# Moving the attention-score matmuls to the head of TensorE's step in a software-pipelined macaron block

## The chip, the cores and the metric

The kernel runs on one NeuronCore of a Trainium2 chip. The metric is the device time of one execution in microseconds: the median of three runs before the change is 2121.16 us (2119.69 to 2121.58). Five engines work in parallel, each through its own instructions in order: TensorE (PE in the rows), VectorE (DVE), ScalarE (ACT), GpSimd (POOL) and SyncE (SP, which here issues all the transfers). They hold each other up through semaphores.

## The reference

The input is 8 x 512 x 512 float32, that is 4096 tokens of 512 features, taken through three layers:

```python
x = x + 0.5 * ffn(_layernorm(x), w_gate_up, w_proj)        # "A"
x = x + attn(_layernorm(x), Wq, Wk, Wv, Wo)                # "B"
x = x + 0.5 * ffn(_layernorm(x), w_gate_up, w_proj)        # "C"

# attn: 32 heads of 16, blocks of 128 tokens; a query block sees its own block and the one before
scores = jnp.einsum('bhnrd,bhncd->bhnrc', qb, kw) * scale
scores = jnp.where(valid, scores, finfo.min); probs = jax.nn.softmax(scores, axis=-1)
out = jnp.einsum('bhnrc,bhncd->bhnrd', probs, vw) ... @ Wo.T

# ffn: ternary weights per group of 64; 512 -> 2 x 2048 -> 512
gate, up = split(x @ tern(w_gate_up).T);  h = silu(gate) * up
return rms_norm(h) @ tern(w_proj).T
```

## The kernel before

The 4096 tokens are 32 blocks of 128. After a head in which the weights are quantised and transposed (to about 150 us) one loop over small *steps* runs, and every engine walks the same list of steps (`step_of(step)`), each in an order that is written out by hand. A block enters the loop every 8 steps. A *step k* below is a step whose number is k modulo 8. In each step TensorE has, in this order:

- `up(..., 0, ps_g)` and `up(..., 1, ps_u)`: gate and up products of a 512-wide chunk of the hidden layer, 32 matmuls each (L919). Steps 0 to 3 are the four chunks of layer A, steps 4 to 7 those of layer C of an older block.
- `down(...)`: the chunk of the step before, times `w_proj` (L964, 4 matmuls with `h_hi`, 4 with `h_lo`).
- `scores(b, g)` of group g of 4 heads (L953). There are eight groups to a block. **They belong to the next step**: `group_at(step + 1, SCORES)`.
- `prob_v(b, g)`, probabilities times values, of the group whose scores were made two steps earlier (L976, into `ps_o`).
- a small matmul that sums squares (L936, steps 4 and 0), and one projection of 12 matmuls (L942, into `ps_m`): Q in step 0, K in step 1, V in step 3, the output projection O in step 7.

VectorE has in each step: `masked_max` (L773, four heads: mask added, row maxima; it reads `ps_s`, the scores of this step), `exp_bias` (L834), in steps 1, 2 and 4 the low part of Q, K or V (L751, named `q`, `k`, `v`), the low part of the probabilities of the group before (L747 `prob`), in even steps `normalise_o` (L783 to L788, which ends with `o_norm`), `gated` (L756), `hidden` (L762), in some steps a residual sum and layer-norm statistics (L800, L867, L738), and last the low part of the hidden chunk (L747 `h_lo`), for which ScalarE must first have made the high part (`h_hi`, L521).

The waits on which the steps below rest:

- `masked_max` waits for `p_s`, which TensorE raises at the third and the fourth of the four score matmuls.
- `scores` waits for `d_mx`: VectorE must have read the scores of the group before, since `ps_s` is one buffer.
- `prob_v` of an even step waits for `d_on`, which `normalise_o` **of the same step** raises, as `ps_o` holds 8 heads; VectorE comes to it after this step's `masked_max`.
- `up` of a step waits for `d_gate` and `d_h` of the step before (`ps_g` and `ps_u` have been read).

ScalarE makes the tanh of the gate (L525), the exponentials (L618, after `d_bias`), `h_hi`, the squares (L635) and the high part of the probabilities (L641). GpSimd adds squares up (L492 to L499), makes the powers and normalised inputs (L451, L455) and their low part (L460, `xh`). The probabilities are transposed by transfers that SyncE issues. For the first of the four blocks of a sequence (block number divisible by 4: 8 of the 32) there is no block before it, so scores have 128 columns instead of 256 and everything that follows them is half as wide; the 24 others have 256.

Of the kernel before, what the change touches and what calls it, by code (L numbers as in the profile page):

```python
# [24 lines left out]
def macaron(nc, x, Wq, Wk, Wv, Wo, w_gate_up, w_proj, out):  # L25
# [42 lines left out]
    SCORES = 12  # L68
# [8 lines left out]
    with ExitStack() as ctx:  # L77
# [6 lines left out]
        def sem(name):  # L84
            return ctx.enter_context(nc.semaphore(name))
# [113 lines left out]
        a_lo = sem("a_lo")  # L199
# [24 lines left out]
        d_mx = sem("d_mx")  # L224
# [19 lines left out]
        t_q, t_k, t_o = sem("t_q"), sem("t_k"), sem("t_o")  # L244
# [5 lines left out]
        def need(eng, s, n):  # L250
            if n > 0:
                eng.wait_ge(s, n)
# [6 lines left out]
        def group_at(step, offset):  # L259

            n = step - offset
            return (n // 8, n % 8) if 0 <= n < 8 * NB else (None, None)

        def groups_by(step, offset):

            return min(max(step - offset + 1, 0), 8 * NB)

        def ffn_at(step):

            b, c = divmod(step - UP_A, 8)  # L270
            if c < 4 and 0 <= b < NB:
                return "A", b, c
            b, c = divmod(step - UP_C, 8)
            if c < 4 and 0 <= b < NB:
                return "C", b, c
            return None, None, None

        def ffn_before(step):

            for t in range(step - 1, UP_A - 1, -1):  # L280
                if ffn_at(t)[0]:
                    return ffn_at(t)
            return None, None, None
# [47 lines left out]
        def first_half(b):  # L331

            return 0 if b % BPS else 1
# [577 lines left out]
        def _(pe):  # L911
# [34 lines left out]
            def scores(b, g):  # L946
                place = b % BPS
                keys = slice(place - 1, place + 1) if place else slice(0, 1)
                for pair in range(2):
                    for o in range(2):  # L950
                        rows = slice(64 * o, 64 * o + 3 * DK)
                        at = o * CH + pair * 2 * P
                        t = pe.matmul(ps_s[:, at + P * first_half(b):at + 2 * P],  # L953
                                      qt[rows, b % QRING, 2 * g + pair, :],
                                      kt[rows, 2 * g + pair, keys, :].rearrange("p a b -> p (a b)"),
                                      start=True, stop=True)
                        if pair:
                            t.then_inc(p_s, 1)
# [41 lines left out]

            def step_of(step):

                s, b, c = ffn_at(step)
                sb_, bb, cb = ffn_before(step)
                first = s == "A" and b == 0
# [15 lines left out]
                s, b, c = ffn_at(step - 1)  # L1021
                if s:
                    if c == 0:
                        need(pe, d_x1 if s == "A" else d_x3, b)
                    down(s, b, c, step)


                b, g = group_at(step + 1, SCORES)
                if b is not None:
                    if step + 1 == SCORES:  # L1030
                        pe.wait_ge(a_lo, 8)
                    need(pe, d_mx, 2 * groups_by(step, SCORES))
                    if g == 0:
                        pe.wait_ge(t_q, 16 * (b + 1))
                        pe.wait_ge(t_k, 16 * (b + 1))
                    scores(b, g)


                b, g = group_at(step, PV)
# [14 lines left out]
                b = block_at(step, SQ_C)  # L1054
# [4 lines left out]
                b = block_at(step, SQ_A)  # L1059
# [7 lines left out]
                b = block_at(step, Q_AT)  # L1067
# [8 lines left out]
                b = block_at(step, K_AT)  # L1076
# [6 lines left out]
                b = block_at(step, V_AT)  # L1083
# [6 lines left out]
                b = block_at(step, WO_AT)  # L1090
# [8 lines left out]
            for step in range(STEPS):  # L1099
                step_of(step)  # L1100
# [18 lines left out]
```

## Time and profile before

| | |
|---|---|
| median of three runs | 2121.16 us |
| the profiled execution's own time | 2121.16 us |
| its span in the trace | 2119.4 us |
| PE busy | 1957.4 us, 92% |
| DVE busy | 1720.2 us, 81% |
| ACT busy | 1390.4 us, 66% |
| POOL busy | 806.2 us, 38% |
| mean granted TensorE clock | 0.966 |

The span is 1.8 us shorter than the profiled execution's time. Busy times are shares of the whole span. The head of the kernel, up to about 260 us, and its last 140 us look different from the middle, so the shares say less than a window does. In the middle the steps follow a fixed pattern: one without a projection is 6.13 us long on TensorE (gate products start at 1010.35 and at 1016.48), one with a projection about 8.7 us, and a block's eight steps take 59.9 us (1003.99 to 1063.87). In a row of the timeline the first number is the start in us, the second the length of the group in us, then engine, line, operation, output<-input, shape and count; in brackets stands how long the engine had been idle before it and what ended that.

### The profile page before, as it was taken

What the parts mean: (1) busy time and instruction counts of PE and PEld (TensorE: products, weight loads), DVE (VectorE), ACT (ScalarE), POOL (GpSimd) and SP (SyncE); (2) the same over time, 40 slices, a digit from 0 to 9 for tenths busy, and PEclk for the clock granted to TensorE, in tenths of its full rate; (3) what the DMA queues carried; (4) which work ended last, traced back from release to release, by engine and by line L of the source; (5) the groups of instructions that cost most, each with busy time, mean ns of one, the idle gap of its engine ahead of it and who ended that gap; (6) DMA issues with size and microseconds to landing.
All of it is one profiled execution on the core that took longest, in us unless ns stands there. A gap on an engine that the chain in (4) does not pass through costs nothing. (4 is left out here: it accounts for less than half of the span.)

```text
span 2119.4 us, 61838 instructions
## 1 busy us (share of the span) xinstructions
PE 1957.4 (92%) x24960; PEld 1424.2 (67%) x24960; DVE 1720.2 (81%) x4411; ACT 1390.4 (66%) x2341; POOL 806.2 (38%) x689
## 2 busy tenths in 40 slices
PE   2448799999999999999999999999999999999777
PEld 2426577777777777777777777777777777777465
DVE  7975788878887888878887888878887888878773
ACT  7834676766776666666776676666676676666662
POOL 1022244444444444434444444434344444433222
PEclk9668899999999999999999999999999999999889
DMA  4222566657675666656656576647665575646651
GB/s 161 92 94 55 101 108 116 114 87 121 103 112 100 102 117 116 112 88 121 105 107 104 98 119 117 109 89 120 112 106 100 97 126 113 109 87 116 115 101 21
DMA packets 759837, 222.15 MB, mean 105 GB/s; under 512 B 744704, under 2 KB 744704, under 8 KB 759040
## 3 DMA queue, kind: packets, MB, share of 16 engines
q1 hardware_dynamic: 759552, 218.20, 58.2%
q8 instruction: 197, 3.23, 0.6%
q14 instruction: 88, 0.72, 0.1%
HBM read 25.17 MB, written 8.39 MB: 16 GB/s over the span
## 5 line engine op out<-in xcount | busy, mean ns | idle before, releaser
L618 ACT ACTIVATE masked<-masked,exp_bias,exp_scale 128x256 f32<-128x256 f32 (+1 forms) x1024 | 501.7, 562 | 40.2 <-DVE exp_bias L834 40.1
L773 DVE CUSTOM_DVE_ANT_0 masked<-ps_s,mask 128x256 f32<-128x256 f32 (+1 forms) x1024 | 337.2, 385 | 0.5 <-DVE prob L747 0.4
L747 DVE TENSOR_TENSOR prob<-masked,prob 128x1024 f16<-128x1024 f32 (+1 forms) x256 | 308.6, 1206 | 8.1 <-ACT prob L641 7.8
L521 ACT ACTIVATE h_hi<-hid 128x512 f16<-128x512 f32 x256 | 160.7, 628 | 222.1 <-DVE hid L762 208.4
L747 DVE TENSOR_TENSOR h_lo<-hid,h_hi 128x512 f16<-128x512 f32 x256 | 199.1, 778 | 112.7 <-ACT h_hi L521 109.9
L492 POOL TENSOR_TENSOR acc_A<-acc_A,sq 128x512 f32<-128x512 f32 x96 | 127.0, 1322 | 428.4 <-ACT sq L635 421.1
L492 POOL TENSOR_TENSOR acc_C<-acc_C,sq 128x512 f32<-128x512 f32 x96 | 122.5, 1276 | 383.6 <-ACT sq L635 383.6
L919 PEld LDWEIGHTS ps_g<-xt_A,wgu_t 128*128 128x128 bf16 x4096 | 246.5, 100 | 22.7 <-DMA xt_A<-xh 1.1
L525 ACT ACTIVATE hid<-ps_g 128x512 f32<-128x512 f32 x256 | 151.8, 593 | 167.3 <-PE ps_g L919 166.3
L919 PE MATMUL ps_g<-xt_C,wgu_t 128*128 128x128 f16 x4096 | 252.5, 220 | 9.2 <-DMA xt_C<-xh 9.2
L919 PE MATMUL ps_g<-xt_A,wgu_t 128*128 128x128 f16 x4096 | 259.0, 223 | 1.0 <-DMA xt_A<-xh 1.0
L919 PE MATMUL ps_u<-xt_A,wgu_t 128*128 128x128 f16 x4096 | 250.1, 219 | 0.0
L919 PE MATMUL ps_u<-xt_C,wgu_t 128*128 128x128 f16 x4096 | 249.9, 219 | 0.0
L919 PEld LDWEIGHTS ps_g<-xt_C,wgu_t 128*128 128x128 bf16 x4096 | 237.4, 99 | 17.8 <-DMA xt_C<-xh 9.4
L641 ACT ACTIVATE prob<-masked 128x1024 f16<-128x1024 f32 (+1 forms) x256 | 239.4, 935 | 0.5
L762 DVE SCALAR_TENSOR_TENSOR hid<-ps_u,h_scale_u,hid 128x512 f32<-128x512 f32 x252 | 188.9, 750 | 57.7 <-DVE hid L756 39.6
L919 PEld LDWEIGHTS ps_u<-xt_A,wgu_t 128*128 128x128 bf16 x4096 | 234.7, 98 | 0.0
L919 PEld LDWEIGHTS ps_u<-xt_C,wgu_t 128*128 128x128 bf16 x4096 | 234.5, 98 | 0.0
L756 DVE SCALAR_TENSOR_TENSOR hid<-hid,ps_g 128x512 f32<-128x512 f32 x256 | 174.1, 680 | 39.6 <-ACT hid L525 39.3
L460 POOL TENSOR_TENSOR xh<-xhat,xh 128x512 f16<-128x512 f32 x96 | 130.6, 1361 | 135.4 <-ACT xh L521 135.4
L976 PEld LDWEIGHTS ps_o<-v,pt 128*128 128x128 f16 x3584 | 107.3, 96 | 70.2 <-issue 63.8
L976 PE MATMUL ps_o<-v,pt 128*128 128x33 f16 x3584 | 132.5, 179 | 21.1 <-DVE o_norm L788 14.6
(150 smaller groups left out, 3191.2 us busy)
## 6 DMA issues: line engine op xcount, KB each, us to landing
stream<-in_L_attn_x_dram SPq DMA_DIRECT2D x32, 256.0 KB, 3.0
pt<-prob SPq DMA_TRANSPOSE x512, 3.2
out_dram<-stream SPq DMA_DIRECT2D x32, 256.0 KB, 2.8
stream<-in_L_ffn_w_gate_up_dram SPq DMA_DIRECT2D x4, 1024.0 KB, 5.4
prob<-in_L_ffn_w_gate_up_dram SPq DMA_DIRECT2D x4, 1024.0 KB, 5.3
stream<-in_L_ffn_w_proj_dram SPq DMA_DIRECT2D x2, 1024.0 KB, 4.8
prob<-in_L_ffn_w_proj_dram SPq DMA_DIRECT2D x2, 1024.0 KB, 4.8
stream<-in_L_attn_Wq_dram SPq DMA_DIRECT2D x1, 1024.0 KB, 5.5
```

The source lines that it names most:

```text
L460: pool.tensor_tensor(out=dst, in0=src, in1=hi, op=ALU.subtract).then_inc(done, 1)
L492: pool.tensor_tensor(out=acc[s][:, :], in0=acc[s][:, :], in1=sq[:, (step - 1) % 2, :], op=ALU.add).then_inc(g_acc[s], 1)
L521: act.activation(dst, src, ACT.Copy, scale=scale).then_inc(done, 1)
L525: act.activation(hid[:, step % 2, :], ps_g[:, :], ACT.Tanh, scale=0.5 * 2.0 ** -XS_LOG2).then_inc(a_tanh[s], 1)
L618: t = act.activation(p, p, ACT.Exp, bias=exp_bias[:, 4 * g + h:4 * g + h + 1], scale=exp_scale[:, 0:1])
L641: act.activation(prob_part(prob[:, g % 2, 0, :, :, :], b), prob_f32(b, g), ACT.Copy).then_inc(a_ph, 1)
L747: dve.tensor_tensor(out=dst, in0=src, in1=hi, op=ALU.subtract).then_inc(done, 1)
L756: dve.scalar_tensor_tensor(out=hid[:, step % 2, :], in0=hid[:, step % 2, :], scalar=1.0, in1=ps_g[:, :], op0=ALU.add, op1=ALU.mult).then_i ...
L762: dve.scalar_tensor_tensor(out=dst, in0=ps_u[:, :], scalar=scale, in1=hid[:, step % 2, :], op0=ALU.mult, op1=ALU.mult).then_inc(d_h[s], 1)
L773: m = dve.tensor_tensor_reduce(masked[:, g % 2, 2 * pair + o, first:2 * P], ps_s[:, o * CH + pair * 2 * P + first:o * CH + (pair + 1) * 2 ...
L919: t = pe.matmul(bank[:, j * P:(j + 1) * P], wgu_t[:, k, at:at + P], xt[s][:, part, k, :], start=(k == 0 and part == 0), stop=(k == KD - 1 ...
L976: t = pe.matmul(ps_o[:, at:at + VW], pt[:, g % 2, part, half, 2 * pair + o, :], v[:, place - 1 + half, hd, 0:VW], start=(n == 0), stop=(n ...
```

## The change

The block of code that issues `scores` moves from behind `down` in step `s - 1` to the head of step `s`. What it waits for is the same. So in TensorE's order the scores of a step are moved past what ended the step before: `prob_v`, the sum of squares and the projection.

```diff
             def step_of(step):
 
+                b, g = group_at(step, SCORES)
+                if b is not None:
+                    if step == SCORES:
+                        pe.wait_ge(a_lo, 8)
+                    need(pe, d_mx, 2 * groups_by(step - 1, SCORES))
+                    if g == 0:
+                        pe.wait_ge(t_q, 16 * (b + 1))
+                        pe.wait_ge(t_k, 16 * (b + 1))
+                    scores(b, g)
+
+
                 s, b, c = ffn_at(step)
...
                     down(s, b, c, step)
-
-
-                b, g = group_at(step + 1, SCORES)
-                if b is not None:
-                    if step + 1 == SCORES:
-                        pe.wait_ge(a_lo, 8)
-                    need(pe, d_mx, 2 * groups_by(step, SCORES))
-                    if g == 0:
-                        pe.wait_ge(t_q, 16 * (b + 1))
-                        pe.wait_ge(t_k, 16 * (b + 1))
-                    scores(b, g)
 
 
                 b, g = group_at(step, PV)
```

TensorE's order from the end of a step 3 into step 4, before. `ps_y_A` is the output of `down`, `ps_s` the scores of step 4, `ps_o` that of `prob_v`, `wv` the V projection; `ps_g` opens step 4:

```order
L964 MATMUL ps_y_A<-wp_t,h_lo 128x512 x4
L953 MATMUL ps_s<-kt,qt 128x256 x4
L976 MATMUL ps_o<-v,pt 128x33 x16
L942 MATMUL ps_m<-wv_hi,xt_B 128x512
...
L942 MATMUL ps_m<-wv_lo,xt_B 128x512
L942 MATMUL ps_m<-wv_hi,xt_B 128x512
L919 MATMUL ps_g<-xt_C,wgu_t 128x128 x32
```

and in the changed kernel:

```order
L964 MATMUL ps_y_A<-wp_t,h_lo 128x512 x4
L976 MATMUL ps_o<-v,pt 128x33 x16
L942 MATMUL ps_m<-wv_hi,xt_B 128x512
...
L942 MATMUL ps_m<-wv_lo,xt_B 128x512
L942 MATMUL ps_m<-wv_hi,xt_B 128x512
L953 MATMUL ps_s<-kt,qt 128x256 x4
L919 MATMUL ps_g<-xt_C,wgu_t 128x128 x32
```

The scores stood ahead of `prob_v` and the 12 projection matmuls and now stand behind them; the next step's gate products follow them.

TensorE's order in an even step with its waits, a step 6, before (the first of a group carries the waits):

```order
L964 MATMUL ps_y_C<-wp_t,h_lo 128x512 x3
L953 MATMUL ps_s<-kt,qt 128x256 [waits d_mx]
L953 MATMUL ps_s<-kt,qt 128x256 x3
L976 MATMUL ps_o<-v,pt 128x33 [waits d_v,d_on,t_pl0,t_ph0]
L976 MATMUL ps_o<-v,pt 128x33 x15
L919 MATMUL ps_g<-xt_C,wgu_t 128x128 [waits d_gate_C]
```

and in the changed kernel:

```order
L964 MATMUL ps_y_C<-wp_t,h_lo 128x512 x3
L976 MATMUL ps_o<-v,pt 128x33 [waits d_v,d_on,t_pl0,t_ph0]
L976 MATMUL ps_o<-v,pt 128x33 x15
L953 MATMUL ps_s<-kt,qt 128x256 [waits d_mx]
L953 MATMUL ps_s<-kt,qt 128x256 x3
L919 MATMUL ps_g<-xt_C,wgu_t 128x128 [waits d_gate_C]
```

The scores of the following step now stand behind `prob_v` and so behind its wait for `d_on`. The orders of the four other engines are the same in both kernels.

## Rows read from the trace of the kernel before

**Rows 1.** The page, busy time of each engine.
```profile
PE 1957.4 (92%) x24960; PEld 1424.2 (67%) x24960; DVE 1720.2 (81%) x4411; ACT 1390.4 (66%) x2341; POOL 806.2 (38%) x689
```

**Rows 2.** Windows, 260 to 1980 us: busy of PE, PEld, DVE, ACT, POOL, clock, DMA.
```profile
260.00:1980.00 1720.00, 1718.44 (x22384) 1248.62 (x22383) 1439.39 (x3865) 1166.85 (x2053) 721.68 (x602) 1.00 0.63 107
```

**Rows 3.** Waits, PE, total, times, longest: whole span; then 260 to 1980 us.
```profile
PE ps_s L953 <- DVE row_max L773: 19.4, 10, 4.0
...
PE ps_o L976 <- DVE o_norm L788: 0.7, 3, 0.4
```

**Rows 4.** Timeline, end of a step 3, start of step 4: PE, then ACT.
```profile
1000.67 0.39 PE L953 MATMUL ps_s<-kt,qt 48*128 48x256 f16 x4
...
1003.99 1.95 PE L919 MATMUL ps_g<-xt_C,wgu_t 128*128 128x128 f16 x32
...
1005.98 0.60 ACT L525 ACTIVATE hid<-ps_g 128x512 f32<-128x512 f32 x1 [1.12 <-PE ps_g L919]
```

**Rows 5.** Timeline, DVE, steps 4 to 6 of the same block.
```profile
1003.00 0.42 DVE L773 CUSTOM_DVE_ANT_0 masked<-ps_s,mask 128x256 f32<-128x256 f32 x1
...
1004.50 0.55 DVE L834 TENSOR_SCALAR exp_bias<-row_max,neg_exp_scale,prob_bias 128x4 f32<-128x4 f32 x1
1004.96 0.68 DVE L751 SCALAR_TENSOR_TENSOR v<-ps_m,v 128x512 f16<-128x512 f32 x1
...
1009.93 0.69 DVE L747 TENSOR_TENSOR h_lo<-hid,h_hi 128x512 f16<-128x512 f32 x1 [0.76 <-ACT h_hi L521]
...
1010.67 0.42 DVE L773 CUSTOM_DVE_ANT_0 masked<-ps_s,mask 128x256 f32<-128x256 f32 x1
...
1012.38 1.22 DVE L747 TENSOR_TENSOR prob<-masked,prob 128x1024 f16<-128x1024 f32 x1
...
1021.67 0.29 DVE L788 TENSOR_TENSOR o_norm<-o_sum,row_inv 128x128 f32<-128x128 f32 x1
```

**Rows 6.** Timeline, `prob_v` of step 6: PE there; then DVE and PE three blocks later.
```profile
1022.20 0.56 PE L976 MATMUL ps_o<-v,pt 128*128 128x33 f16 x16
...
1199.86 0.29 DVE L788 TENSOR_TENSOR o_norm<-o_sum,row_inv 128x128 f32<-128x128 f32 x1 [0.44 <-issue]
...
1200.30 0.55 PE L976 MATMUL ps_o<-v,pt 128*128 128x33 f16 x16 [0.38 <-DVE o_norm L788]
```

**Rows 7.** Timeline, step 6 of a block with 128 columns: DVE and PE.
```profile
1140.48 0.29 DVE L788 TENSOR_TENSOR o_norm<-o_sum,row_inv 128x128 f32<-128x128 f32 x1
...
1142.02 0.37 PE L976 MATMUL ps_o<-v,pt 128*128 128x33 f16 x8
```

**Rows 8.** Timeline, a step 2 from its start to `prob_v`: PE, DVE and POOL.
```profile
1049.02 1.95 PE L919 MATMUL ps_g<-xt_A,wgu_t 128*128 128x128 f16 x32
...
1050.34 0.69 DVE L751 SCALAR_TENSOR_TENSOR k<-ps_m,k 128x512 f16<-128x512 f32 x1 [2.19 <-ACT k L521]
...
1050.90 1.17 POOL L460 TENSOR_TENSOR xh<-xhat,xh 128x512 f16<-128x512 f32 x1 [3.30 <-ACT xh L521]
...
1050.94 2.20 DVE L747 TENSOR_TENSOR prob<-masked,prob 128x1024 f16<-128x1024 f32 x1
...
1053.68 0.29 DVE L788 TENSOR_TENSOR o_norm<-o_sum,row_inv 128x128 f32<-128x128 f32 x1
...
1054.74 0.57 PE L976 MATMUL ps_o<-v,pt 128*128 128x33 f16 x16
```

**Rows 9.** Timeline, PE, a step 5 and 6 where no chunk of C runs yet.
```profile
247.00 0.61 PE L953 MATMUL ps_s<-kt,qt 48*128 48x256 f16 x4 [4.02 <-DVE row_max L773]
...
249.65 0.61 PE L976 MATMUL ps_o<-v,pt 128*128 128x33 f16 x16 [2.04 <-DVE o_norm L788]
```

**Rows 10.** TensorE's clock behind idle time: a row of the timeline, two windows.
```profile
1994.31 0.38 PE L942 MATMUL ps_m<-wk_hi,xt_B 128*128 128x512 f16 x1 [1.17 <-DVE q L751]
...
1987.30:1991.30 4.00, 3.94 (x27) 2.00 (x28) 3.82 (x14) 1.13 (x2) 1.90 (x3) 0.57 0.34 66
1994.20:1997.40 3.20, 2.76 (x14) 1.11 (x15) 3.16 (x11) 2.50 (x5) 0.00 (x0) 1.00 0.70 132
```

## The prediction, made before the changed kernel ran

> **What bounds the kernel now.** I read the page's busy times first: TensorE is busy for 92% of the span and VectorE for 81% [rows 1]. The shares mix a head and a tail with the loop, so the windows come next. From 260 to 1980 us TensorE is busy for 1718.4 of 1720 us at full clock, while VectorE has 1720 - 1439 = 281 us idle [rows 2]. The view of waits says the same: TensorE waits 0.7 us in that stretch for VectorE's `o_norm`, in three places, and every wait of its scores for `row_max`, 19.4 us in all, lies outside it; the second row is of that stretch, the first of the whole span [rows 3]. So the middle is TensorE's, without a gap, and only two things can move the time there: the matmul work itself, or a new wait that stops TensorE. The change adds and removes no instruction, so the question is whether something becomes late. For that the timeline is read around a projection, from the scores forward, engine by engine.
>
> **What the change moves.** Each step's scores stay between the same `down` and the same `up`, so TensorE's work per step is the same, but VectorE gets the scores later by all that they are moved past. In steps without a projection that is `prob_v`, at most its 0.56 us [rows 6]. That costs 0.1 to 0.2 us at most: VectorE comes to `masked_max` of step 5 at 1010.67 [rows 5], some 0.3 us behind the start of TensorE's step, and in steps 3, 6 and 7 later still. Behind a projection it is some 3 us: the scores of step 4 ran at 1000.67 and now run where step 4's gate products began, at 1003.99 [rows 4].
>
> **Step 4, the term that decides.** When do the scores arrive? A switch from 512-column matmuls to the 48-row scores shows a gap of about 0.10 us beyond the pitch of the matmuls before, so they start at 1004.09. They take 0.39 us, and an engine that waits for TensorE starts 0.04 us after the end (gate products end at 1003.99 + 1.95 = 1005.94, ScalarE starts at 1005.98 [rows 4]). `masked_max` of step 4 can start at 1004.09 + 0.43 = 1004.52; before it started at 1003.00 [rows 5]. From its start to that of the instruction after `exp_bias` it is 1.71 us where nothing disturbs (1010.67 to 1012.38 [rows 5]), so V's low part starts at 1006.23 instead of 1004.96. It is 1.27 us late, and not 1.52, because before `exp_bias` took 0.55 us instead of its usual 0.3 [rows 5].
>
> Does VectorE make that up? From 1004.96 to the `o_norm` of step 6 its only idle time is 0.76 us for `h_hi` and twice 0.21 us between `gated` and `hidden`. Both are latencies of a chain that starts on VectorE itself (`hidden`, then ScalarE's `h_hi`, then `h_lo` [rows 5]) and move with it. So the whole 1.27 us arrives at step 6. There `o_norm` ended at 1021.67 + 0.29 = 1021.96 and TensorE wanted `prob_v` at 1022.20 [rows 5, 6]: 0.24 us of slack. How long TensorE needs after `o_norm` is seen three blocks later, where it did wait: 1199.86 + 0.29 = 1200.15 to 1200.30, 0.15 us [rows 6]. The new start is 1021.96 + 1.27 + 0.15 = 1023.38, **1.18 us later than 1022.20**. `prob_v` of step 6 starts at the same time after the step's begin in both orders (scores, up, down before it, or up, down, scores), so all of it is idle time of TensorE. Behind the waiting `prob_v` stand the next scores and the next gate products; nothing else can run.
>
> Where `o_norm` was already the last (as at 1200.30), the stall grows by the full 1.27. Of the 24 blocks with 256 columns one has its step 6 in the head, 23 lie in the loop. I read step 6 of each: in 12 `prob_v` starts 0.24 us behind `o_norm`, as at 1022.20, in 11 only 0.15, as at 1200.30. Sum: 12 x 1.18 + 11 x 1.27 = **28.1 us**.
>
> **Blocks with 128 columns.** In step 6 `o_norm` ends at 1140.77 and `prob_v` starts at 1142.02 [rows 7]: 1.25 - 0.15 = 1.10 us of slack, and the delay is smaller, as `masked_max` is shorter. No stall, 0 us for 8 blocks (bound: 1.27 - 1.10 = 0.2 each, 1.4 in all).
>
> **Step 2, behind the K projection.** Before, VectorE finished `masked_max` early and then idled 2.19 us for K [rows 8]. Now `masked_max` starts at 1049.02 + 0.53 = 1049.55 (1049.02 is where the projection ends and step 2's gate products start [rows 8], 0.53 the 0.10 + 0.43 from above), and K's low part at 1051.26 instead of 1050.34: 0.92 us late. If the rest followed by that, `o_norm` would end at 1053.97 + 0.92 = 1054.89 and `prob_v` start at 1055.04 instead of 1054.74 [rows 8]: a stall of 0.30 us, 23 times 6.9 us. But the low part of the probabilities took 2.20 us here against 1.22 in step 5 [rows 5, 8], and its end less 1.22 is 1051.92, close to where GpSimd's `xh` ends (1052.07). It stood behind that instruction. GpSimd's `xh` follows ScalarE and TensorE and stays; started at 1051.86 instead of 1050.94, VectorE would hardly wait, and end about 0.1 us later than before. I take 0 and keep 6.9 as the upper bound. The Trainium skill has a rule for it: SBUF — State Buffer, Who interferes with whom, says that VectorE and GpSimd share one port pair, which is locked for a whole instruction. By that rule the stall of step 2 is 0; by VectorE's delay alone it would be 0.30 us, and the sum would be 6.9 us higher. The trace's 2.20 us against 1.22 agrees with the rule.
>
> **Steps 1, 0 and the switches.** After Q and O `masked_max` is late by about 1.6 and 0.2 us. Step 1 has no `prob_v` that waits for `d_on`, and its gate products are read more than 4 us before TensorE needs the buffer. Neither costs anything. The number of switches between full-height and 48-row matmuls is the same, but one from `prob_v` to scores is not in this trace. Nearest is the 0.10 us gap in front of the scores; the new one may cost between 0.10 us less and 0.10 us more, 250 times: -25 to +25 us. I take 0, since scores behind a projection and scores behind `down` show the same gap, and one gap goes where the other comes.
>
> **Head and tail.** There TensorE waits for VectorE anyway: in one step the scores wait 4.02 us for `row_max`, and then `prob_v` waits 2.04 us for `o_norm` [rows 9]. Taking the first of these waits away only makes the second longer; the 19.4 us are no gain. Three V steps lie there, where VectorE's delay goes straight into the time: 3 x 1.27 = 3.8 us. About 1 us more I estimate for the other projections of the tail. Together **5 us**, bounds 0 and 12.
>
> **Sum.** The profiled execution: span 2119.4 + 1.8 around it = 2121.2, equal to the median of the runs. 2121.2 + 28.1 + 5 = **2154 us**, 1.6% slower.
>
> **Rivals.**
>
> *Slack absorbs it.* VectorE idles 281 us in the middle [rows 2] and the delays are 23 x 1.27 = 29 us. For it: the totals, and that TensorE and VectorE drift apart by up to a step. Against it: the idle time lies in steps 1, 2 and 4, ahead of the point where the delay arises or as latency of the chain, and not between 1004.96 and 1021.96. It would give 2121 us.
>
> *Faster.* The scores' wait for `d_mx` is never last in the new order. If the other waits in head and tail did not grow, 19.4 us [rows 3] would be won: 2121 - 19 = 2102 us. It decides if in those steps VectorE's next `masked_max` does not wait for scores behind `prob_v`. Against it are rows 9. A cheap switch from `prob_v` to scores would add up to 25 us on this side.
>
> *The stall costs clock too.* 23 stalls of 1.2 us might each lower TensorE's granted clock. In the tail it stood at 0.57 for 4.0 us behind a wait of 2.26 us, a loss of 4.0 x 0.43 = 1.7 us; 23 x 1.7 = 39 us more, 2193 us. Against it: a wait of 1.17 us, as long as the new ones, was followed by 1.00 [rows 10]. The Trainium skill, TensorE: Matmul & The Clock Gate, What's actually happening, says the slow state is the default and activity releases it, so idle time can bring it back. By that rule alone the time would be the 2193 of this rival; the second window of rows 10 speaks for a wait this short being harmless.
>
> *The change does not do what it says.* The orders show that it does, and that no other engine moves; this has no chance of its own.
>
> **How the numbers follow.** Forecast (stalls at step 6, 2135 to 2180): 0.75. Slack absorbs it: 0.09. Faster: 0.09. Clock: 0.07. Range: 2120 to 2180, which holds the forecast's case with the bounds of steps 2, the tail and half of the switches' ones, and reaches down to the case without a change. This kernel's measurement tells a difference from none at about 0.2%, 4 us. Faster: 0.09. Within 0.2%: 0.08, which is the absorbed case but for 0.01 that a few stalls remain. Slower: 0.75 + 0.07 + 0.01 = 0.83.
>
> **What would show it.** Right: in the waits of 260 to 1980 us, `ps_o` <- `o_norm` grows from 0.7 us to about 28 us in some 23 waits of 1.2 to 1.4 us, all in step 6 of blocks with 256 columns; the period of such a block grows from 59.9 to 61.1 us, that of a block with 128 columns does not; VectorE's `masked_max` of step 4 is released by TensorE about 0.5 us behind the projection; the clock stays 1.00. Wrong: TensorE busy for all of the middle again (absorbed, or only the switches count), a step without a projection that is not 6.13 us long (the switches), waits in step 2 (K), or a clock below 1 behind the stalls.

## The result and the profile after

The changed kernel takes 2159.82 us, the median of 4 runs (2157.36 to 2160.76), against 2121.37 us (2119.69 to 2122.94, 4 runs) of the kernel before beside it: a ratio of 1.0179 with a 95% interval of 1.0162 to 1.0197. It is 1.8% slower. The forecast was 2154 us, in the range of 2120 to 2180. The profiled execution took 2157.68 us with a span of 2155.9, 36.5 us more than the 2119.4 before.

The page of the changed kernel, busy times [rows 1] and the granted clock in 40 slices:

```profile
PE 1957.3 (91%) x24960; PEld 1435.5 (67%) x24960; DVE 1691.1 (78%) x4411; ACT 1391.6 (65%) x2341; POOL 803.5 (37%) x689
...
PEclk9668899999999999999999999999999999999889
```

Its windows (columns as in [rows 2]), over the stretch that answers to 260 to 1980 us, with as many steps and now 1752.4 us long, and over the 4 us behind the longest stall:

```profile
261.00:2013.40 1752.40, 1720.91 (x22380) 1261.05 (x22378) 1416.54 (x3879) 1168.11 (x2054) 718.64 (x602) 1.00 0.61 106
1038.05:1042.05 4.00, 4.00 (x77) 3.76 (x78) 2.70 (x5) 4.00 (x8) 1.30 (x2) 1.00 1.13 167
```

TensorE does the same work, 1957.3 us against 1957.4, in a longer span. The middle had 1.6 us without it; now it has 1752.40 - 1720.91 = 31.5 us, and its clock is 1.00 throughout. The waits of the changed kernel, the first row of the whole span, the others of the middle [rows 3]:

```profile
PE ps_o L976 <- DVE o_norm L788: 52.8, 31, 6.7
...
PE ps_o L976 <- DVE o_norm L788: 26.0, 24, 1.5
PE ps_o L976 <- DMA pt<-prob: 3.1, 6, 0.6
PE ps_m L942 <- issue: 0.9, 2, 0.7
PE ps_m L942 <- DMA ot<-oh: 0.2, 1, 0.2
```

The wait that was 0.7 us is now 26.0. Twenty-two of the 24 stalls are 0.99 to 1.49 us long, all in step 6 of a block with 256 columns; with the two others (0.39 and 0.15) they make the sum. The second row was not forecast. Together the four rows of the middle are 30.2 us.

I measured every step from one start of `ps_g` to the next in both traces. The 231 steps of the loop (steps 24 to 254) grew by 32.4 us in all, by position in the block:

| step | 0 | 1 | 2 | 3 | 4 | 5 | 6 | 7 |
|---|---|---|---|---|---|---|---|---|
| growth, us | +3.0 | 0.0 | +0.6 | **+4.6** | -0.7 | -0.2 | **+25.8** | -0.7 |

What stands before the loop grew by 0.95 us and the tail by 3.1. These are the 36.5.

How a stall comes about is seen in the timeline of the changed kernel, from step 4 of a block to its step 6 (the block of [rows 4, 5, 6]):

```profile
1018.30 0.39 PE L953 MATMUL ps_s<-kt,qt 48*128 48x256 f16 x4
1018.63 1.96 PE L919 MATMUL ps_g<-xt_C,wgu_t 128*128 128x128 f16 x32
1018.87 0.42 DVE L773 CUSTOM_DVE_ANT_0 masked<-ps_s,mask 128x256 f32<-128x256 f32 x1 [1.13 <-PE ps_s L953]
1020.57 0.68 DVE L751 SCALAR_TENSOR_TENSOR v<-ps_m,v 128x512 f16<-128x512 f32 x1
...
1037.62 0.29 DVE L788 TENSOR_TENSOR o_norm<-o_sum,row_inv 128x128 f32<-128x128 f32 x1
1038.05 0.55 PE L976 MATMUL ps_o<-v,pt 128*128 128x33 f16 x16 [1.49 <-DVE o_norm L788]
1038.54 0.39 PE L953 MATMUL ps_s<-kt,qt 48*128 48x256 f16 x4
1038.86 0.84 PE L919 MATMUL ps_g<-xt_C,wgu_t 128*128 128x128 f16 x12
```

The gate products of step 4 used to begin where the scores begin now. Against that point, 1018.30, `masked_max` starts 0.57 us later and V's low part ends at 1021.25, which is 2.95 us; before, V's low part ended 1004.96 + 0.68 - 1003.99 = 1.65 us behind it [rows 4, 5]. That is 1.30 us late, and 17 us later TensorE stands for it, with the next scores and gate products behind the waiting `prob_v`. The stall of this block is the longest: `prob` (from 1021.17, 1.57 us instead of 1.22, beside GpSimd's `xhat`) adds 0.35 us to the delay. In 10 of the 22 blocks the stall is 1.12 to 1.14 us and the step grows by 1.26 to 1.29.

### The profile page after: what moved, and what is told of

Same layout as the page of the kernel before. It is cut to its first block and busy times, and to the rows that moved or that the text cites. A ratio compares the mean times of both kernels' runs of the same rounds, so it can differ in the third digit from the quotient of the medians.

```text
span 2155.9 us, 61838 instructions
## 1 busy us (share of the span) xinstructions
PE 1957.3 (91%) x24960; PEld 1435.5 (67%) x24960; DVE 1691.1 (78%) x4411; ACT 1391.6 (65%) x2341; POOL 803.5 (37%) x689
## 5 line engine op out<-in xcount | busy, mean ns | idle before, releaser
L492 POOL TENSOR_TENSOR acc_A<-acc_A,sq 128x512 f32<-128x512 f32 x96 | 126.8, 1321 | 456.8 <-ACT sq L635 449.7
L747 DVE TENSOR_TENSOR prob<-masked,prob 128x1024 f16<-128x1024 f32 (+1 forms) x256 | 281.8, 1101 | 5.7 <-ACT prob L641 5.5
L492 POOL TENSOR_TENSOR acc_C<-acc_C,sq 128x512 f32<-128x512 f32 x96 | 122.5, 1276 | 383.2 <-ACT sq L635 383.2
L919 PEld LDWEIGHTS ps_g<-xt_C,wgu_t 128*128 128x128 bf16 x4096 | 232.3, 99 | 32.4 <-issue 19.4
L919 PEld LDWEIGHTS ps_g<-xt_A,wgu_t 128*128 128x128 bf16 x4096 | 236.6, 100 | 22.9 <-issue 18.5
L976 PEld LDWEIGHTS ps_o<-v,pt 128*128 128x128 f16 x3584 | 122.8, 96 | 142.5 <-issue 98.8
L976 PE MATMUL ps_o<-v,pt 128*128 128x33 f16 x3584 | 129.9, 178 | 71.4 <-DVE o_norm L788 52.8
L756 DVE SCALAR_TENSOR_TENSOR hid<-hid,ps_g 128x512 f32<-128x512 f32 x256 | 174.1, 680 | 22.6 <-ACT hid L525 22.5
```

Source lines behind the costliest of these rows:

```text
L492: pool.tensor_tensor(out=acc[s][:, :], in0=acc[s][:, :], in1=sq[:, (step - 1) % 2, :], op=ALU.add).then_inc(g_acc[s], 1)
L747: dve.tensor_tensor(out=dst, in0=src, in1=hi, op=ALU.subtract).then_inc(done, 1)
L756: dve.scalar_tensor_tensor(out=hid[:, step % 2, :], in0=hid[:, step % 2, :], scalar=1.0, in1=ps_g[:, :], op0=ALU.add, op1=ALU.mult).then_i ...
L919: t = pe.matmul(bank[:, j * P:(j + 1) * P], wgu_t[:, k, at:at + P], xt[s][:, part, k, :], start=(k == 0 and part == 0), stop=(k == KD - 1 ...
L976: t = pe.matmul(ps_o[:, at:at + VW], pt[:, g % 2, part, half, 2 * pair + o, :], v[:, place - 1 + half, hd, 0:VW], start=(n == 0), stop=(n ...
```

## The experiments

All times are medians beside runs of the kernel before on the same chip; the ratio has its 95% interval. The kernel before had medians of 2120.71 to 2123.15 us beside them, so differences of 1 or 2 us are read from the traces and not from the medians. "Growth" is that of the loop against the kernel before, by steps, as in the table above. Their waits "in the middle" are those from 262 us to 1980 or 1985 us.

**V's scores at the old place.** The scores of step 4, which pass the V projection, stay between `down` and `prob_v`; all others move.

```diff
+                if step % 8 != 4:
+                    issue_scores(step)          # head of the step
 ...
                     down(s, b, c, step)
+                if (step + 1) % 8 == 4:
+                    issue_scores(step + 1)      # old place
```

> The changed kernel, but the scores of step 4 are issued where they were before (in step 3 behind down, ahead of prob_v and the V projection); the scores of all other steps stay at the head of their step. Theory (V step): only the scores behind the V projection make o_norm of step 6 late. The waits of ps_o for o_norm in step 6 (26.0 us in the loop) vanish; what stays is step 3 (4.6 us, prob_v for the transposed probabilities) and 1 to 2 us in the tail: 2121 + 6 to 8 = 2128 us (2124 to 2132). Rival (every projection counts alike): the four projections share the 38 us, so a quarter goes and 2150 us remain. Rival (the place behind prob_v costs in every step): about 2159, nothing changes.

2137.32 us, 1.0064 (1.0049 to 1.0079): 9 us more than expected, and outside the expected range, yet 22.5 us of the loss are gone. The loop's growth fell from 32.4 to 11.9, step 6 from 25.8 to 8.7, step 3 from 4.6 to 1.6. Waits in the middle:

```profile
PE ps_o L976 <- DVE o_norm L788: 8.5, 22, 0.8
```

V's scores are the main cause, but 22 small stalls stay that this theory had no reason for.

**V's scores alone.** The kernel before, with only step 4's scores at the head of the step (the condition above turned round).

> The kernel before, but the scores of step 4 alone are issued at the head of step 4, behind the V projection. Theory (V step): the waits of step 6 are all there, 25.8 us, with the 3.0 us of step 0 that follow from VectorE being late, and 2 to 3 us in head and tail; step 3's 4.6 us are not there, since K's low part is not late: 2121 + 31 = 2152 us (2147 to 2156). Rival (every projection counts alike): 2121 + 10 = 2131 us.

2146.13 us, 1.0106 (1.0089 to 1.0123): 6 us under the expectation and 1 us under its range, as step 6 gave 22.0 where 25.8 was expected and step 0 gave 0.2 where 3.0 was. Nothing else grows by more than 0.3; `ps_o` waits for `o_norm` 20.6 us in 21 places. This one move by itself makes two thirds of the loss.

**Scores behind `prob_v`, ahead of the projection.** Nothing is moved past a projection.

```diff
+                issue_scores(step + 1)
+
                 b = block_at(step, Q_AT)
```

> The scores of step s+1 are issued in step s behind prob_v and the sum of squares, but ahead of the projection, so they are moved past prob_v and its wait for o_norm and past nothing else. Theory (V step): the scores come 0.4 us later than before, VectorE is not there yet, the loop loses nothing; head and tail lose 0 to 3 us: 2123 us (2119 to 2127). Rival (the scores now stand behind prob_v's wait for o_norm, and this closes a loop from VectorE to TensorE and back): most of the 38 us stay, 2145 us or more.

2124.95 us, 1.0009 (1.0000 to 1.0019), within the expected range: nearly all of the cost lies in the projections. The place behind `prob_v` is not free either. The loop grows by 1.8 us only, but as +6.7 in step 6, where none was expected, and -4.9 elsewhere: `ps_o` waits for `o_norm` 6.2 us in 21 places.

**`normalise_o` first in step 6.** TensorE as changed; on VectorE the three operations of line 788's function stand ahead of `masked_max` in step 6.

```diff
                 b, g = group_at(step, NORM)
-                if b is not None and g % 2:
+                if b is not None and g % 2 and step % 8 != 6:      # behind the probabilities
 ...
+                if b is not None and g % 2 and step % 8 == 6:      # ahead of masked_max
+                    normalise_o(b, g // 2)
```

> The changed kernel, but in step 6 VectorE does normalise_o ahead of masked_max, so that o_norm of step 6 is there some 3 us before prob_v wants it; the work and its sum on VectorE stay. Theory (VectorE is late as a whole): gated of step 6, which ended 0.6 us behind o_norm, ends when it did before, at about 7.4 us of a step of 7.77, and the gate products of step 7 wait for it instead: the waits of ps_o for o_norm vanish from step 6, waits of ps_g for hid of about the same 1.2 us take their place, time 2159 us (2154 to 2163). Rival (the wait for d_on is the cost, other work of TensorE would have had room): the 26 us go, 2134 us.

2171.73 us, 1.0225 (1.021 to 1.0241): 13 us more than expected, and 12 more than the changed kernel. Waits in its middle:

```profile
PE ps_g L923 <- DVE hid L756: 26.9, 21, 1.6
PE ps_m L946 <- DMA ot<-oh: 10.9, 16, 1.6
```

`prob_v` no longer waits for `o_norm` (0.5 us are left), and the same 26 us stand one instruction group later, at the gate products of step 7, which wait for VectorE to have read the buffer. So it is VectorE's queue that is late, and making one of its operations early only passes the wait on. The second row is new, below.

**`normalise_o` first in every even step**, where the idle time that VectorE has in step 4 can take it.

> The changed kernel with one edit on VectorE alone: the three operations of normalise_o (0.83 us in all) stand at the head of the even steps, ahead of masked_max, instead of behind the probabilities. TensorE's order stays that of the change. Theory A (the delay that VectorE takes on behind the V projection travels through its queue to step 6): in step 4 VectorE idles until the scores come, the 0.83 us go into that idle time, and of the lateness of 1.3 us some 0.45 to 0.5 is left. It shows in step 6 or 7 as waits of about 0.4 us, about 10 us in all instead of 26; the total falls from 2160 to about 2144 (2138 to 2150). In step 6 itself o_norm comes early, so what waits there is the gate product for the hidden buffer, not prob_v. Theory B (the loss belongs to the place of the scores in TensorE's queue, whatever VectorE does): about 2160, unchanged. Theory C (as the other run with normalise_o first in step 6 showed, an earlier o_norm makes ScalarE's and SyncE's copy of it collide with others): over 2160 with waits of the O projection for ot.

2154.83 us, 1.0158 (1.0143 to 1.0173), outside the ranges of all three theories: 5 us above that of A, 5 below B and C. Step 6 fell to +12.1, half, as theory A says, but step 7 grew by 14.4, by the waits for `ot` that theory C names. Its waits in the middle:

```profile
PE ps_g L919 <- DVE hid L756: 13.7, 21, 1.1
PE ps_m L942 <- DMA ot<-oh: 12.7, 17, 1.6
```

Where SyncE issues `ot` and the O projection starts, in this kernel's timeline and, in the second fence, in that of the changed kernel (step 7 starts at 1038.88 and at 1038.86):

```profile
1039.57 1.29 SPq L352 DMA_TRANSPOSE xt_A<-xh  x1
1040.95 2.55 SPq L352 DMA_TRANSPOSE ot<-oh  x1
...
1045.57 0.39 PE L942 MATMUL ps_m<-wo_hi,ot 128*128 128x512 f16 x1 [0.83 <-DMA ot<-oh]
```

```profile
1038.43 1.29 SPq L352 DMA_TRANSPOSE xt_A<-xh  x1
1040.08 1.23 SPq L352 DMA_TRANSPOSE ot<-oh  x1
...
1044.58 0.38 PE L942 MATMUL ps_m<-wo_hi,ot 128*128 128x512 f16 x1
```

The transpose of `ot` is issued 2.07 us into step 7 instead of 1.22, since the probabilities of step 6 come later against TensorE and SyncE takes its transposes in order (`prob` ends at 1038.22 and 1037.08, `xt_A` follows 1.35 us behind it in both). It also lands 4.6 us after its issue instead of 3.9. In the changed kernel it landed 0.6 us before the O projection; here the O projection waits 0.83 us for it.

**`normalise_o` first in step 4 only.**

> The changed kernel with normalise_o ahead of masked_max in step 4 only (in the run with it first in all even steps the waits for o_norm in step 6 went, but 13 to 14 us came back as waits of the O projection for ot in step 7, as in the run with it first in step 6 alone). Theory A (the stall of step 6 is VectorE's lateness from step 4, and the waits for ot come from moving o_norm of step 6 alone): the 0.83 us of normalise_o go into VectorE's wait for the scores of step 4, the growth of step 6 falls from 26 to 12 or 13 us, step 7 stays at -0.7, the total is 2145 to 2147. Theory B (the waits for ot are caused by the earlier o_norm of step 4 as well): step 7 grows by some us and the total stays above 2150.

2143.58 us, 1.0103 (1.0089 to 1.0117), 1.4 us under the range of theory A: 16 us of the loss are gone, by an edit on VectorE alone, without TensorE's order being touched. Step 6 grows by 14.2, step 7 by -0.6; the waits:

```profile
PE ps_o L980 <- DVE o_norm L788: 13.8, 22, 1.2
```

Theory A, and the waits for `ot` come from `o_norm` of step 6. The mean stall shrinks by 11.6 / 22 = 0.53 us and not by the 0.83 of the operations. Where `masked_max` of step 4 still starts 0.24 us behind `ps_g` it shrinks by 0.7 to 0.85 us. In the others `o_norm` itself takes up to 0.74 us instead of 0.29, beside GpSimd's sum (L492), so `masked_max` starts up to 0.53 us behind `ps_g`, and `prob` takes 1.54 us instead of 1.22 beside GpSimd's `xhat`: there it mostly shrinks by 0.24 us.

**The dose.** The scores of step 4 stand inside the V projection, behind 9 of its 12 matmuls.

```diff
                 for k in range(KD):
+                    if k == KD - 1 and between is not None:
+                        issue_scores(between)
```

> The dose. The changed kernel, but the scores of step 4 stand inside the V projection, behind 9 of its 12 matmuls; every other step keeps them at its head. They come 0.65 us (three matmuls of 0.22) earlier than in the changed kernel, so V's low part, which also waits for the end of the projection, is late by 0.65 less. Theory A (the stall of step 6 is the lateness of V's low part minus a small slack, one for one): each of 22 stalls shrinks by 0.65 us, 14 us in all, the total about 2146 (2143 to 2149), with waits of o_norm of about 0.5 us each. Theory B (a threshold: the stall is there whenever the scores stand behind prob_v, not graded by the delay): about 2160, or 2137 as with the scores at the old place.

2144.75 us, 1.0109 (1.0092 to 1.0126), as theory A expects: step 6 grows by 13.6 instead of 25.8, 0.55 us less for the mean stall where 0.65 was expected; `o_norm` is waited for 12.8 us in 22 places. Delay and stall go together.

**SyncE: the probabilities' transposes first.** On SyncE alone, the transposes of `prob` are issued ahead of those of `q` and `k` in a step.

> The changed kernel with one edit on SyncE alone: in each step the transposes of the probabilities are issued ahead of those of Q and K. Theory A (step 3 grew by 4.6 us since K's late low part holds SyncE at the transpose of kt, and the pt transposes are queued behind it): prob_v's six waits for pt in step 3 go, and the total falls by 3 to 5 us to about 2156 (2154 to 2158), the waits of step 6 unchanged at 26 us. Theory B (the late probabilities themselves, not the queue): no change, 2160. Rival C: kt and qt land later, and the scores of the next block's first step wait for them: some 2160 or more.

2154.58 us, 1.0153 (1.0137 to 1.0169). Step 3 falls from +4.6 to +0.1, all else stays (step 6 +25.4); no wait for `pt` is left in the middle. Theory A.

**V's and K's scores at the old place**, then also O's, then also Q's, so that only the scores of steps 3, 5, 6 and 7 are moved, past nothing but `prob_v`:

> The changed kernel, but the scores of steps 4 and 2 (behind the V and the K projection) stand at the old place, the others at the head of the step. Beside the run with step 4 alone at the old place (2137) it gives K's share. Theory A (K's delay of 0.25 us at o_norm is carried into the following steps and into step 6): step 6's growth falls from 8.7 to about 4 us, step 3's from 1.6 to 0; the total 2130 to 2132. Theory B (what was left at step 6 with the V scores at the old place comes only from prob_v of step 6 being wanted earlier): K's share is 2 us or less, total 2135 to 2137.

> The changed kernel, but the scores of steps 0, 2 and 4 (behind the O, the K and the V projection) stand at the old place; those of 1 (behind Q), 3, 5, 6 and 7 at the head of the step. Against the run with 2 and 4 at the old place (2134) it gives O's share. Theory A (step 0 grows by 2.8 us since the later scores of step 0 make VectorE's residual sum late, for which the Q projection waits): step 0 falls to 0 or below, the total is 2130 to 2131. Theory B (the Q projection waits for another reason): 2133 to 2134 with step 0 at +2.8.

> The changed kernel, but the scores of all four steps behind a projection (0, 1, 2, 4) stand at the old place; only those of 3, 5, 6 and 7, which pass nothing but prob_v, stand at the head of the step. The prediction gave this part of the change 0 us. Theory A (what is left in step 6 and step 0 comes from prob_v and what follows it being wanted 0.4 us earlier, since the next step's scores no longer stand ahead of it): in step 6 scores(7) are moved, so its waits of about 0.3 us stay, 6 us in all; in step 0 scores(1) stand ahead of prob_v again, so the Q projection is wanted late enough and step 0's 1.7 go. Total 2127 to 2130, loop +3 to +5. Theory B (the leftovers come from late scores behind Q): step 6 and step 0 both at 0, total 2121 to 2123. Theory C (step 0's 1.7 come from the moved scores of step 7): step 0 stays at +1.7, total 2130 to 2132.

| scores at the old place | median, us | ratio | loop | step 0 | step 2 | step 3 | step 6 |
|---|---|---|---|---|---|---|---|
| none (the change) | 2159.82 | 1.0179 | +32.4 | 3.0 | 0.6 | 4.6 | 25.8 |
| V | 2137.32 | 1.0064 | +11.9 | 3.0 | 0.6 | 1.6 | 8.7 |
| V, K | 2133.63 | 1.0059 (1.0044 to 1.0074) | +7.1 | 2.8 | -0.7 | 0.4 | 6.4 |
| V, K, O | 2131.56 | 1.0043 (1.0029 to 1.0057) | +5.8 | 1.7 | -0.6 | 0.4 | 6.4 |
| V, K, O, Q | 2123.56 | 1.0005 (0.9996 to 1.0014) | +3.0 | -1.2 | -0.6 | 0.4 | 6.7 |

By the loops, taken back in this order, V's place is worth 20.5 us, K's 4.8, O's 1.3, Q's 2.8, and the rest 3.0. K's total lies between its two theories: the stalls of step 6 lost 2.3 us where 4.7 was expected. With O's, step 0 lost 1.1 us of its 2.8, less than half of what theory A said; the other 1.7, and another 1.2 below the kernel before, went with Q's scores. In the last kernel 21 waits for `o_norm` stay (6.2 us), and the loop grows by 3.0, as its theory A says (steps 0, 2, 4 and 7 give back 3.7). Its total is 3 us under theory A, since what lies outside the loop is 0.7 us shorter than before and not 4 longer, as in the kernels above it. Its step 6, a block with 256 columns:

```profile
1022.04 0.29 DVE L788 TENSOR_TENSOR o_norm<-o_sum,row_inv 128x128 f32<-128x128 f32 x1
1022.48 0.55 PE L976 MATMUL ps_o<-v,pt 128*128 128x33 f16 x16 [0.19 <-DVE o_norm L788]
1022.96 0.39 PE L953 MATMUL ps_s<-kt,qt 48*128 48x256 f16 x4
1023.29 0.90 PE L919 MATMUL ps_g<-xt_C,wgu_t 128*128 128x128 f16 x13
```

The step began at 1016.81. `o_norm` ends 5.52 us into it, as in the kernel before (1021.96 - 1016.48), but nothing stands between `down` and `prob_v` any more, which is wanted at 5.31 instead of 5.72. The slack of 0.24 us becomes a stall of 0.35.

**A candidate to beat both.** Scores behind `prob_v` and ahead of the projection, but those of step 7 ahead of `prob_v`, where the 6.7 us arose.

> A candidate to beat both kernels. Scores behind prob_v and ahead of the projection, as in the run that came to 2125, but those of step 7 ahead of prob_v as before. In that run the loop was 1.8 us longer than before: +6.7 in step 6, since prob_v no longer stood behind the next scores and was wanted 0.4 us earlier than o_norm could come, and -4.9 in all other steps. Theory A (these are two separate things): the waits of step 6 go, the rest stays, the loop is 4 to 5 us shorter than before, the total 2117 to 2119. Theory B (the -4.9 is only time given back by the stalls of step 6, which let VectorE catch up): it goes with them, and the total is 2121 to 2123.

2121.68 us, 0.9998 (0.9989 to 1.0007): the total that theory B gives. The stalls of step 6 went (+0.1) and so did part of the gain elsewhere: step 0 from -1.7 to -0.4, step 7 from -1.2 to -0.4. The loop is 2.7 us shorter than before, where theory A had 4 to 5, and head and tail are 3.1 longer. Nothing here beats the kernel before.

## Why the prediction came out

**The middle is TensorE's, and the change adds no work: right.** 1957.3 against 1957.4 us busy, and TensorE's idle time in the middle went from 1.6 to 31.5 us, 29.9 of the 32.4 us that the loop grew. The view of waits names 30.2 of the 31.5.

**Steps without a projection: nothing, wrong by a little.** The last row of the table is this part of the change alone, and the loop grew by 3.0 us, 6.7 of it in step 6, where 0.1 to 0.2 was the most allowed and the sum has no term. The prediction looked at how late VectorE gets the scores. It left out the other half: what stood behind the moved scores is wanted 0.41 us earlier, counted from `ps_g` (the 5.31 and 5.72 us above). It is the same fact that it used correctly for step 6 with all scores moved, where the two cancel. The total of that kernel, 2123.56, can't be told from no change.

**Step 4: right in mechanism and nearly in size.** Lateness 1.30 us where 1.27 was worked out, `masked_max` 0.57 behind the projection where 0.53 was. Delay and stall go together: the smaller dose, and `normalise_o` put into idle time, each took some 0.55 us off the mean stall. The term was 28.1 us and measured 25.8. There are 22 stalls and not 23, as one block of 256 columns has its step 6 in the tail. In 14 blocks the step grew by 1.09 to 1.29 us, in one by 1.63. In the other 7, each the first behind a block of 128 columns, it grew by 0.94 or 0.95 where the forecast has 1.27: there the delay was not carried whole. Step 4 of such a block, GpSimd and VectorE, before and then after:

```profile
469.46 2.08 POOL L455 TENSOR_SCALAR xhat<-stream,mean_var_A,rstd_A 128x512 f32<-128x512 f32 x1 [0.18 <-POOL rstd_A L451]
469.78 0.99 DVE L747 TENSOR_TENSOR prob<-masked,prob 128x512 f16<-128x512 f32 x1
```

```profile
475.07 2.09 POOL L455 TENSOR_SCALAR xhat<-stream,mean_var_A,rstd_A 128x512 f32<-128x512 f32 x1 [0.18 <-POOL rstd_A L451]
476.73 0.68 DVE L747 TENSOR_TENSOR prob<-masked,prob 128x512 f16<-128x512 f32 x1
```

Before, `prob` started 0.32 us into GpSimd's `xhat` and took 0.99 us; now it starts 1.66 us into it and takes 0.68. In all seven this gives back 0.3 us of the delay. The prediction looked only for idle time in which VectorE could catch up, and not for instructions that would become shorter.

The cause is not V alone either. With V's scores back, 8.7 us of this step remained; with V's alone moved, it grew by 22.0. The two together are more than 25.8, so the causes overlap: one stall covers both.

**128-column blocks: right.** Growth of their step 6 is 0.0; their period went from 57.91 us to 57.86. That of the others went from 59.7 to 60.4, to 60.6 to 62.3; 61.1 was forecast, which left out steps 3 and 0.

**Step 2: the value right, a step of its working wrong.** It grew by 0.6 us in 29 blocks, close to 0 and far from 6.9. The hold of `prob` behind GpSimd was expected to go; it moved to `exp_bias`:

```profile
1127.34 0.42 DVE L773 CUSTOM_DVE_ANT_0 masked<-ps_s,mask 128x256 f32<-128x256 f32 x1 [2.20 <-PE ps_s L953]
1128.56 1.16 POOL L460 TENSOR_TENSOR xh<-xhat,xh 128x512 f16<-128x512 f32 x1 [2.27 <-ACT xh L521]
1128.84 0.90 DVE L834 TENSOR_SCALAR exp_bias<-row_max,neg_exp_scale,prob_bias 128x4 f32<-128x4 f32 x1
1129.66 0.68 DVE L751 SCALAR_TENSOR_TENSOR k<-ps_m,k 128x512 f16<-128x512 f32 x1
1130.26 1.21 DVE L747 TENSOR_TENSOR prob<-masked,prob 128x1024 f16<-128x1024 f32 x1
```

This is step 2 of the changed kernel. `prob` takes its usual 1.21 us instead of 2.20 [rows 8], but `exp_bias`, three times its usual 0.29, ends at 1129.74, with `xh` at 1129.72. Counted from the start of the scores, as the prediction counts, K's low part came 1.56 us later where 0.92 was worked out, and `o_norm` 0.57 instead of 0.1 (0.25 counted from the gate products). `prob_v` then starts 0.15 us behind `o_norm`, which is as close as it ever comes, so the slack was used up and the 0 was in part luck: in the one block where `o_norm` was already 0.28 us late before, step 2 grew by 0.30. The delay travels on into step 6. With V's scores at the old place the stall there is 0.2 us shorter in ten of the 22 blocks once K's are back too, and these are the 2.3 us that K's scores are worth there. The Trainium skill, SBUF — State Buffer, Who interferes with whom, which has the shared port pair locked for a whole instruction, agrees: the one that issues first keeps the pair, and the other blocks fully, here until GpSimd's instruction ends. Beside GpSimd's `xhat` the traces differ from that rule, and the measurement decides: the `prob` of 469.78 above ended at 470.77, 0.77 us before `xhat` did, and that of 476.73 was not held at all.

**What K's delay does elsewhere: missed.** The prediction followed it through VectorE only. It also holds SyncE. From the changed kernel (step 3 starts at 1133.25), then the same point before:

```profile
1130.40 1.76 SPq L352 DMA_TRANSPOSE kt<-k  x1
1132.25 3.84 SPq L352 DMA_TRANSPOSE pt<-prob  x2
...
1138.30 2.80 SPq L352 DMA_TRANSPOSE pt<-prob  x2
1139.13 0.55 PE L976 MATMUL ps_o<-v,pt 128*128 128x33 f16 x16 [0.40 <-DMA pt<-prob]
```

```profile
1051.40 1.40 SPq L352 DMA_TRANSPOSE kt<-k  x1
1052.91 3.57 SPq L352 DMA_TRANSPOSE pt<-prob  x2
```

`kt` is issued 3.30 us into step 2 instead of 1051.40 - 1049.02 = 2.38, all that stands behind it on SyncE follows, and `prob_v` of step 3 waits for `pt` in six blocks. With some tenths in steps where the wait is too short for a row, these are the 4.6 us of step 3, and the swap on SyncE took them away. With V's scores at the old place and K's moved only 1.6 us were left. SyncE is as late there (`kt` 3.30 us into the step, as above), but V's scores stand ahead of `prob_v` of step 3 again, which in blocks without a wait is then wanted at 5.72 us and not at 5.31. So step 3 has both halves: `pt` is late by K's scores, and `prob_v` is wanted 0.41 us earlier by V's.

**Step 0: missed.** The first Q matmul waits until VectorE's residual sum has read the O projection from the same buffer, from the changed kernel:

```profile
1114.53 0.74 DVE L867 SCALAR_TENSOR_TENSOR stream<-ps_m,out_scale,stream 128x512 f32<-128x512 f32 x1
1115.37 0.38 PE L942 MATMUL ps_m<-wq_hi,xt_B 128*128 128x512 f16 x1 [0.23 <-issue]
```

The Q matmul starts 0.10 us behind that sum. Step 0 grew in 12 blocks, by 1.00 us in the first step of the loop and by 0.12 to 0.27 in eleven others, 3.0 in all. That it is Q being wanted earlier can be read where the sum hardly moved. In one block it ends 6.09 us behind the gate products before and 6.11 after (859.77 - 853.68 and 872.98 - 866.87). Before, the Q matmul started at 6.35 (860.03), as in steps where it waits for nothing; after, at 6.21 (873.08), where in steps without a wait it starts at 5.94. The growth goes when the scores of step 1 stand ahead of Q again (the Q row of the table). Apart from the first step it went too with `normalise_o` first in step 6, where the sum is done in time.

**The switches: right.** Steps 1, 4, 5 and 7 changed by 0.0 to -0.7 us over 29 blocks each, at most 0.03 us a step, far from the bound of 0.10.

**Head and tail: 4.1 us where 5 was put.** That the waits of the scores for `row_max` only change place is right: in the whole span `ps_o` for `o_norm` went from 14.6 to 52.8 us, of which 26.0 lie in the middle. The scores' own waits for `row_max` went from 19.4 to 2.1. Three V steps at 1.27 were said to make 3.8 of the 5. With V's scores back at the old place head and tail still grew by 4.0, which seems to speak against it, but that tail has another cost. The tail from step 255 on, of the changed kernel and of that one (columns as in [rows 2]), and 3 us of the last K projection where V's, K's and O's scores are back:

```profile
2006.70:2155.90 149.20, 107.71 (x1314) 77.75 (x1312) 87.62 (x222) 71.59 (x120) 35.93 (x33) 0.87 0.43 78
1985.30:2135.30 150.00, 110.59 (x1314) 78.14 (x1312) 87.68 (x222) 71.57 (x120) 35.87 (x33) 0.85 0.43 78
2001.00:2004.00 3.00, 3.00 (x8) 1.07 (x7) 2.96 (x11) 2.29 (x4) 0.00 (x0) 0.50 0.76 144
```

The same 1314 matmuls take 2.9 us longer in the second, at a lower mean granted clock; the kernel before has 107.69 us. Less these 2.9 us its head and tail grew by 1.1, so V's scores are worth some 3 us of the 4.1, an estimate from these rows and near the 3.8. When Q's scores are put back too (2131.56 to 2123.56 us, of which the loop explains 2.8), head and tail fall from 3.9 to -0.7. TensorE's busy time in that tail falls by 2.3 of these 4.6 us (110.94 to 108.67). The last K projection shows it: in the kernel of the third row TensorE had been busy for 0.60 us from 1997.70 to 2000.00, waiting 1.70 for `row_max`, and the projection then ran at 0.50, the lower level (1.2 GHz); with Q's scores back it ran at 1.00. In the other kernels head and tail grew by 1.7 to 8.0 us, so this is a coarse number.

**The rivals.** *Slack absorbs it* is out: 22 stalls. *Faster* is out: in the head the waits for `row_max` fell from 13.9 to 1.7 us, and those of `prob_v` grew from 4.8 to 18.4. The waits from 150 to 262 us, before and then after:

```profile
PE ps_s L953 <- DVE row_max L773: 13.9, 6, 4.0
...
PE ps_o L976 <- DVE o_norm L788: 3.0, 2, 2.0
...
PE ps_o L976 <- DMA pt<-prob: 1.8, 1, 1.8
```

```profile
PE ps_o L976 <- DVE o_norm L788: 9.1, 2, 6.7
PE ps_o L976 <- DMA pt<-prob: 5.3, 3, 3.4
...
PE ps_o L976 <- issue: 4.0, 1, 4.0
...
PE ps_s L953 <- DVE row_max L773: 1.7, 2, 1.0
```

*Clock* is out for the changed kernel: 1.00 behind a stall of 1.49 us, and the same busy time as before in the tail. The Trainium skill, TensorE: Matmul & The Clock Gate, What's actually happening, has idle time bring the slow state back; no wait of the middle here, up to 1.5 us, did, while the tail above has the lower level behind a stretch with little work.

By the parts, the 32.4 of the loop were forecast as 28.1: the step-6 term 2.3 too high, steps 3 and 0 with 7.6 left out, and some -1 in the others. That the total is so near is in part luck, because these partly cancel.

## What to carry to other kernels

When instructions that feed another engine are moved past a projection, follow the lateness through every queue that waits for them (here VectorE's, and SyncE's transposes behind it) and up to the next place where TensorE needs something back; total idle time of the late engine says nothing, only its idle time between those two points, and instructions there that get shorter or longer beside another engine. Ask too what stood behind the moved instructions: it is wanted earlier by their duration. If such an order is needed, put independent work of the late engine into the wait that arises, as `normalise_o` in step 4 did for 16 us, and look at what the next queue makes of it.

## What the runs showed of the hardware

- The hold behind GpSimd's `xh` fell even on a VectorE instruction of 128x4 elements: `exp_bias` took 0.90 us instead of 0.29 and ended within 0.02 us of `xh`.
- Beside GpSimd's `xhat` (2.08 us) VectorE's `prob` was held for 0.3 us when it started 0.3 us into it, and not at all when it started 1.66 us into it.
- Idle times of TensorE of 0.99 to 1.49 us, 22 times in the loop, left its granted clock at 1.00. In a tail with little work it fell to 0.50 behind a wait of 1.70 us, and one such tail cost 2.9 us of busy time.
- The gap between full-height and 48-row matmuls is nearly the same behind `prob_v`, behind a projection and behind `down`. The scores start 0.49, 0.31 and 0.96 us after the group before them, where full-height matmuls in their place start 0.41, 0.21 and 0.87 us after it: 0.08 to 0.10 us. The 116 steps of positions 1, 4, 5 and 7 changed by 0.03 us each at most, on average.
